# Attention turns: which engine copies which of a quad's three turned pieces, and when

## The diff under test

ACT copies piece 1 of a quad right behind piece 0, ahead of the next quad's exponentials, in both layers; DVE no longer copies piece 1, and copies piece 2 in both layers. Before, ACT copied piece 0 in layer 0 and pieces 0 and 2 in layer 1 (piece 2 between the two pairs of exponentials), and DVE copied pieces 1 and 2 in layer 0 and piece 1 in layer 1. The order of the ring and PE's list stay as they are.

```diff
@@ ScalarE's loop over the quads
                             if 0 <= t < NQ:
                                 turned(t, 0)
+                                turned(t, 1)
                             if t + 1 < NQ:
                                 exps(t + 1, 0)
-                            if 0 <= t < NQ and mask is not None:
-                                turned(t, 2)
-                            if t + 1 < NQ:
                                 exps(t + 1, 1)
                             if 0 <= t - 1 < NQ:
                                 weighed(t - 1)
@@ VectorE's loop over the quads
                                 maxima(t + 1, 0)
                                 maxima(t + 1, 1)
                             if 0 <= t < NQ:
-                                turned(t, 1)
-                                if mask is None:
-                                    turned(t, 2)
+                                turned(t, 2)
```

## The computation

```python
# x: (8, 112, 256), ctx: (8, 375, 256), 16 heads of 16
def cross_attention(q_in, ctx, w_q, w_k, w_v, w_out, scale, mask):   # biases left out here
    q = (q_in @ w_q).reshape(8, 112, 16, 16)
    k = (ctx @ w_k).reshape(8, 375, 16, 16)
    v = (ctx @ w_v).reshape(8, 375, 16, 16)
    scores = jnp.einsum('bqha,bkha->bqkh', q, k)      # layer 1 alone adds mask[None, :, :, None]
    attn = jax.nn.softmax(scores * scale, axis=2)
    out = jnp.einsum('bqkh,bkha->bqha', attn, v).reshape(8, 112, 256)
    return out @ w_out

x = x + cross_attention(layernorm(x), ctx, ...)       # layer 0, no mask
x = x + routed_ffn(layernorm(x))
x = x + cross_attention(layernorm(x), ctx, ..., mask) # layer 1, mask
x = x + bit_ffn(layernorm(x))
```

## The kernel as it stood

| | |
|---|---|
| time, median of 3 runs | 782.3 us (781.62 to 786.86) |
| profiled execution: time, span | 776.57 us, 774.5 us |
| PE busy | 571.8 us (74%) |
| DVE busy | 413.5 us (53%) |
| ACT busy | 356.3 us (46%) |
| POOL busy | 147.8 us (19%) |
| PE, 100 to 190 us (layer 0) | busy 81.76 of 90 us |
| PE, 580 to 680 us (layer 1) | busy 90.12 of 100 us |
| granted TensorE clock in both stretches | 1.00 |

### Profiler output for the unedited kernel

How to read it: one execution, slowest core, us unless ns; L and a number is a source line. 1 busy time by engine, 2 the same in 40 slices (tenths; PEclk the granted TensorE clock), 3 DMA queues, 4 the chain that set the end, 5 groups by cost and what they waited for, 6 DMA issues and landing times. The chain is left out here.

```text
span 774.5 us, 14634 instructions
## 1 busy us (share of the span) xinstructions
PE 571.8 (74%) x5357; PEld 482.4 (62%) x5357; DVE 413.5 (53%) x1210; ACT 356.3 (46%) x816; POOL 147.8 (19%) x210
## 2 busy tenths in 40 slices
PE   4798999998448009999999940588889988827643
PEld 3676777776327009989899930476677777715432
DVE  3677677677421701343233253466656566648785
ACT  2676666666220004232232321357777777744520
POOL 1132333332100260000000055022323323100000
PEclk9899999999756558999999985789999999976978
DMA  5100000000198255554554213200000000000001
GB/s 150 58 15 8 22 22 2 2 1 2 31 347 270 86 186 204 184 198 154 187 191 157 75 58 106 88 22 22 8 16 21 2 2 2 2 2 1 0 1 47
DMA packets 38938, 57.11 MB, mean 74 GB/s; under 512 B 4410, under 2 KB 32083, under 8 KB 38740
## 3 DMA queue, kind: packets, MB, share of 16 engines
q1 hardware_dynamic: 37332, 52.50, 21.2%
q0 software_dynamic: 1536, 3.67, 1.5%
HBM read 47.91 MB, written 8.26 MB: 73 GB/s over the span
## 5 line engine op out<-in xcount | busy, mean ns | idle before, releaser
L788 PE MATMUL a_ring<-ident,a_e 112*125 112x112 f32 x768 | 102.2, 284 | 3.0 <-ACT a_e L411 3.0
L788 PEld LDWEIGHTS a_ring<-ident,a_e 112*125 112x125 f32 x768 | 90.7, 192 | 19.9 <-issue 14.8
L1118 ACT ACTIVATE ex_h_t<-ex_h,b_e 128x128 f32<-128x128 f32 x168 | 48.0, 369 | 97.9 <-PE ex_h L1370 97.9
L577 DVE CUSTOM_DVE_ANT_0 a_e<-a_s,a_mask 112x375 f32<-112x375 f32 x128 | 65.2, 542 | 39.3 <-issue 21.9
L1370 PE MATMUL ex_h<-ex_xg_t,w_s 128*128 128x128 f32 x672 | 80.9, 280 | 0.1
L1370 PEld LDWEIGHTS ex_h<-ex_xg_t,w_s 128*128 128x128 f32 x672 | 79.1, 197 | 0.5 <-DVE ex_xg_t L1265 0.5
L570 DVE TENSOR_REDUCE a_mx<-a_s 112x2 f32<-112x750 f32 x64 | 59.7, 933 | 32.7 <-PE a_s L779 32.7
L419 ACT ACTIVATE a_et<-a_ring 125x448 f32<-125x448 f32 x96 | 51.5, 536 | 53.1 <-PE a_ring L788 53.1
L411 ACT ACTIVATE a_e<-a_e,a_shift 112x375 f32<-112x375 f32 x128 | 70.4, 599 | 11.9 <-DVE a_shift L582 11.1
L1382 PE MATMUL ex_y<-w_s,ex_h_t 128*128 128x256 f32 x336 | 75.8, 379 | 0.0
L411 ACT ACTIVATE a_e<-a_s,a_shift 112x375 f32<-112x375 f32 x128 | 66.4, 571 | 12.5 <-DVE a_shift L582 12.2
(11 more groups left out here) (253 smaller groups left out, 849.9 us busy)
## 6 DMA issues: line engine op xcount, KB each, us to landing
w_s<-in_L_ffn_W SPq DMA_DIRECT2D x21, 1024.0 KB, 5.0
w_all<-in_L_ffn_W SPq DMA_DIRECT2D x8, 1024.0 KB, 11.9
a_ctx<-in_ctx SPq DMA_DIRECT2D x16, 375.0 KB
x_slots<-ex_zeros SPq DMA_DIRECT2D x1, 2688.0 KB
ex_xg<-x_slots SPq DMA_DIRECT2D x21, 128.0 KB, 4.9
y_slots<-ex_y_sb SPq DMA_DIRECT2D x21, 128.0 KB, 1.7
b_all<-in_L_ffn_b SPq DMA_DIRECT2D x1, 1024.0 KB
wu<-in_L_ffn_w SPq DMA_DIRECT2D x1, 1024.0 KB, 5.9
```

The source lines that it names most:

```text
L577: ins = v.tensor_tensor_reduce(out=es[:, t % 2, r, 0:SK], in0=s[0:S, r * 512:r * 512 + SK], in1=mask_sb[:], scale=1.0, scalar=-3.0e38, op0 ...
L788: last = nc.tensor.transpose(bank("et", t, kc)[0:KP, r * S:(r + 1) * S], es[:, t % 2, r, kc * KP:(kc + 1) * KP], ident[0:S, 0:S])
L1118: last = a.activation(h_t[:, i % 2, f], hb[i % 2][:, f * 128:(f + 1) * 128], ACT.Gelu, bias=b1_e[:, i % 2, f:f + 1])
```

## Timing with the edit

Faster: a run takes 3.2% less time than it did.

| | before | after |
|---|---|---|
| time, median | 781.96 us (778.59 to 786.86, 4 runs) | 758.69 us (751.83 to 761.17, 4 runs) |
| ratio, 95% interval | | 0.9684 (0.9601 to 0.9767) |
| profiled execution: time, span | 776.57 us, 774.5 us | 757.5 us, 755.8 us |

The change made the kernel about 3% faster: 781.96 - 758.69 = 23.3 us by the medians. In two later series, beside other kernels, the same kernel measured 0.9716 (0.9665 to 0.9766) and 0.9721 (0.9689 to 0.9753) of the time before. The likeliest time forecast was 766 us, the range 757 to 777.

A forecast was written before the change was run, and what follows sets the result against it. PE's own list was taken to set the pace in both attention loops. Gains of 8.8 us in layer 0, 5.3 us in layer 1 and the keys' smaller waits made about 16 us: 766 us, between 757 and 777.

The forecast's parts named there:

- five places behind piece 1's neighbours: In the ring: where values and context turns were said to stand, waiting until piece 1's bank is read; no separate size.
- "smaller waits": Both attention loops: the keys' waits for piece 1, given no size of their own within the total of about 16 us.
- the sum: Waits won over 126 value products and 36 turns a layer: 8.8 us in layer 0, 5.3 us in layer 1.
- the wait is handed on to the output product: Layer 1: the output product behind the context turns takes over most of their wait, so little of the turns is won.
- ScalarE's order: Price in layer 0: exponentials up to 0.54 us later, still ahead of the next scores; little on PE's path.
- The strongest rival: ScalarE's loop paces layer 0: 32 quads lose 0.54 us each, 17 us, giving 790 us; slower by over 1%: 0.05.

## Review

### Why the forecast was right in direction and cause, and one term of it too small

- **The main cause.** PE, which is busy for about nine tenths of the two attention loops, stood idle until a PSUM bank was free again. The weights of four heads (a quad) are turned in three pieces, and these share a ring of four banks with the other products; the second half of the next values, the keys and the second context turn each come four places behind piece 1 in one kind of quad and need its bank. VectorE had read piece 1 only behind two maxima, about 3.9 us after the quad's scores started; ScalarE has read it after 2.4 us. The waits for it, 4.4 us ahead of the values and 3.9 us ahead of the context turns in layer 0, and 4.5, 4.2 and 4.6 us (the keys) in layer 1, are gone. In the profiled executions the loops over the quads went from 165.7 to 154.1 us and from 164.0 to 153.4 us, 22.2 us together, beside 23.3 us by the medians. The prediction told the place loosely ("five places behind piece 1's neighbours"), but had the bank, the late reader and the waits right.
- **It is the moment of the copy, not the engine's load.** With ScalarE copying the same pieces, but piece 1 behind the exponentials, the kernel took 826.1 us, 5.8% more than before the change; between the two pairs of exponentials 775.0 us. With pieces 1 and 2 exchanged between the engines, and so the same number of copies on each, the gain was gone (787.4 us). With the old division and VectorE only reading piece 1 earlier, a part of it came (773.9 us).
- **Mis-sized: the keys, above all in layer 1.** From rows of two stretches of the kernel before, the prediction summed 8.8 us for layer 0 and 5.3 us for layer 1 from the values and the context turns, which leaves about 2 us for the keys' "smaller waits" in its total of about 16. The loops gained 11.6 and 10.6 us. Over the whole loop the keys had waited 1.6 us for piece 1 in layer 0 and 4.6 us in layer 1, there as long as the values (4.5 us). The values the sum had put too high, at 4.9 and 5.3 us against 4.4 and 4.5, since it scaled by products a wait that comes once in a set of four quads. The stretch of 100 us of layer 1 from which the sum was scaled had shown 1.6 us for the keys; it left out the opening quads of the loop, one of which alone held a wait of 1.9 us. In the steady part of layer 0 the quad with keys alone fell from 4.87 to 4.52 us, 0.35 us, where the timeline had shown PE idle for only 0.13 us: after the change the keys' first product begins 0.25 us before the modelled end of the transposes ahead of it, while before it began 0.13 us behind. So the keys' wait cost more than its idle time, and there stood in no row at all (in layer 1 it cost 0.64 us for a row of 0.40). For the quad with values and keys the row was right: 0.73 us gained for one of 0.74. With the exchanged pieces the keys' quad took 4.88 us again.
- **Right: the wait is handed on to the output product.** In layer 1 the quad with the context turns fell only from 5.22 to 5.07 us; the turns' 4.2 us of waiting became 2.7 us at the product behind them. The prediction had piece 2 there come "no earlier"; it came later, read by VectorE 4.06 us or more after the scores, where ScalarE had read it after 3.8. In layer 0 the same quad fell from 5.43 to 4.91 us, as VectorE's copy of piece 2 took the place of its copy of piece 1; the product waited 1.5 us there in all, which the sum had not charged.
- **Right: ScalarE's order had room for one more copy, and little beyond.** In the quads with keys alone the exponentials ended 0.25 us ahead of the next scores, in those with context turns 0.46 us. Over the whole of layer 0 the scores' waits for exponentials rose from 6.4 to 7.2 us (about 0.2 us a set went in the steady part, and more came in the opening and closing quads): a price of 0.8 us. The strongest rival, that ScalarE's chain becomes the pace, did not come true with two copies; it did with three: every kind of quad in layer 0 then takes 4.84 to 5.05 us, and the kernel 763.8 us. (The 790 us given for that rival took 9 us for the gain of layer 1, where the prediction's own sum had 5.3; with that it would have been about 794.)
- **What stayed after the change.** Two limits lay within 0.2 us of each other: piece 2 ahead of the output product, and GpSimd's split of the new context ahead of the next values. Moving the product alone only moved the wait (quads of 4.91 and 4.71 us became 4.59 and 5.04). Moving it and waiting for the context by halves took four quads from 19.39 to 19.07 us and the kernel to 752.2 us beside 757.1, the fastest version tried.

### What to carry to other kernels

Where PE's products share a ring of PSUM banks, place each copy by when its bank is wanted, not by which engine has less to do: here the place of one copy of 0.5 us in ScalarE's list moved the kernel from 757 to 826 us. Sum the waits over the whole loop and over every unit behind the bank, and look at the spacing of a repeated instruction (here the scores) beside the idle rows. Before one wait is taken away, see how far behind the next one lies on the same path: it takes over, as the output product's wait for piece 2 did here, and then the values' wait for GpSimd.

### What the runs showed of the hardware

Copies on ScalarE that follow one another without a wait overlap: one copy of a piece took 0.54 us, two in a row 0.98 us and three 1.42 us, so each further one costs 0.44 us. This made the second copy ahead of the exponentials cheaper than the 0.54 us that the prediction charged. The Trainium skill states such an overlap (ScalarE: Activation LUTs, section What ACT_TABLE_LOAD costs), of about 93 ns; the traces here agree, with 0.10 us.

The clock granted to TensorE in the last 30 us differs between executions of one and the same kernel: its mean was 0.61 of full speed (between its levels of 1.2 and 2.4 GHz) over the last 31.6 us in one profile of the kernel after the change, and 0.73 over the last 29.6 us in another. PE had been busy 28.95 and 27.90 of the 40 us before that, at 0.84 in both. The last products (`bf_t`) had a median of 421 ns in the first and 273 ns in the second, and the bit FFN took 90.0 us against 88.0. Since the kernel is the same, these 2 us are no effect of the change, and a reason to read a gain from the loops as well as from the end.
